# Second GAT layer: where the first row tile's exponential is turned and split

**Profile.** The page is one execution under the profiler, slowest core; times in us unless marked ns, Lnnn a source line. Parts: engine busy times, 40 slices in busy tenths (PEclk is TensorE's granted clock), DMA queues, the critical chain, the costliest instruction groups (busy, mean ns, idle before and its releaser), DMA issues.

```text
span 1198.1 us, 20786 instructions
## 1 busy us (share of the span) xinstructions
PE 1083.9 (90%) x7873; PEld 909.4 (76%) x7873; DVE 993.6 (83%) x1698; ACT 655.0 (55%) x1070; POOL 147.6 (12%) x155
## 2 busy tenths in 40 slices
PE   5988669988888988699999999999979999999996
PEld 2543546666666666599999899999978888788885
DVE  6888899999999999796785699999897765277864
ACT  6443789999998999522300276676711311232431
POOL 1000000000000000000028020120510015321111
PEclk9999779999999999899999999999989999999998
DMA  4011302020202020552244701203041114245111
GB/s 139 27 53 52 132 1 87 1 87 1 87 2 87 6 87 1 190 187 95 79 128 140 252 28 38 79 2 117 26 176 59 36 66 176 69 146 186 66 64 49
DMA packets 39858, 98.94 MB, mean 83 GB/s; under 512 B 4467, under 2 KB 17147, under 8 KB 39765
## 3 DMA queue, kind: packets, MB, share of 16 engines
q1 hardware_dynamic: 39766, 97.66, 23.8%
HBM read 70.74 MB, written 26.90 MB: 81 GB/s over the span
## 4 chain that ended last, share of the span: by engine, by line
PE 60%; DVE 25%; issue 10%; ACT 3%; DVEq 1%; POOL 1%; DMA 1%; POOLq 0%; ACTq 0%
PE psum L921 14%; PE psum L1004 13%; DVE R L1534 12%; PE psum L969 11%; PE psum L1032 9%; DVE R L1520 6%; PE psum L954 3%; PE psum L700 3%; PE psum L985 1%; DVE LC L1498 1%; PE psum L804 1%; DVE R L1400 1%; PE psum L1015 1%; DVE R L1399 1%; ACT R L1153 1%
## 5 line engine op out<-in xcount | busy, mean ns | idle before, releaser
L863 PE MATMUL psum<-ident,R 128*128 128x128 f32 (+3 forms) x1200 | 158.8, 281 | 49.9 <-ACT R L1153 49.5
L863 PEld LDWEIGHTS psum<-ident,R 128*128 128x128 f32 (+3 forms) x1200 | 129.1, 143 | 90.9 <-ACT R L1153 80.7
L1534 DVE CUSTOM_DVE_ANT_0 R<-R,LC 128x1250 f32<-128x1250 f32 x120 | 175.4, 1463 | 0.0
L1153 ACT ACTIVATE R<-R,row_max 128x1250 f32<-128x1250 f32 x120 | 161.4, 1345 | 5.5 <-DVE row_max L1534 4.0
L877 PE MATMUL psum<-R 128*64 128x256 f32 (+3 forms) x1200 | 148.5, 386 | 0.0
L1169 ACT COPY R<-psum 128x1280 f32<-128x1280 f32 x120 | 143.3, 1194 | 1.5 <-PE psum L863 1.5
L921 PE MATMUL psum<-w_hi,x1T_hi 128*128 128x256 f32 (+1 forms) x480 | 136.0, 283 | 2.2 <-issue 1.5
L921 PE MATMUL psum<-w_lo,x1T_hi 128*128 128x256 f32 (+1 forms) x480 | 135.0, 281 | 0.0
L921 PE MATMUL psum<-w_hi,x1T_lo 128*128 128x256 f32 (+1 forms) x480 | 134.8, 281 | 0.0
L1520 DVE SCALAR_TENSOR_TENSOR R<-R 128x1250 f32<-128x1250 f32 x80 | 122.1, 1526 | 0.0
L1980 POOL TENSOR_TENSOR rstd<-rstd,minus_half 128x1 f32<-128x1 f32 (+1 forms) x40 | 32.0, 801 | 720.0 <-DVE rstd L1547 720.0
(11 more groups left out here) (223 smaller groups left out, 2613.1 us busy)
## 6 DMA issues: line engine op xcount, KB each, us to landing
R<-rows_spill SPq DMA_DIRECT2D x20, 625.0 KB, 5.3
rowbuf<-rows_spill SPq DMA_DIRECT2D x14, 625.0 KB, 5.1
lc_spill<-LC SPq DMA_DIRECT2D x9, 625.0 KB
LC<-lc_spill SPq DMA_DIRECT2D x9, 625.0 KB, 5.9
res_spill<-colbuf SPq DMA_DIRECT2D x36, 128.0 KB, 2.0
R<-res_spill SPq DMA_DIRECT2D x9, 512.0 KB, 3.5
R<-in_x_dram SPq DMA_DIRECT2D x1, 3456.0 KB
res_spill<-R SPq DMA_DIRECT2D x9, 384.0 KB
```

The costliest lines, as they stand in the source:

```text
L863: last = e.transpose(turn0[r % 2][0:m, s, 0:n_dst], ring[0:n_dst, r % RING0, s * P:s * P + m], ident[0:n_dst, 0:n_dst])
L1153: e.activation(ring[0:m, r % RING0, :], ring[0:m, r % RING0, :], ACT.Exp, bias=row_max[0:m, r % RING:r % RING + 1], scale=-1.0, accum_out= ...
L1534: e.tensor_tensor_reduce(slot, slot, LC[0:m, i, :], 1.0, MIN_CEILING, ALU.add, ALU.min, row_max[0:m, r % RING:r % RING + 1]).then_inc(S.le ...
```

**Old kernel.**

| what | number |
|---|---|
| profiled execution, its own time | 1199.95 us |
| its span | 1198.1 us |
| granted TensorE clock, mean | 0.976 of full speed |
| TensorE matmul busy | 1083.9 us (90%) |
| VectorE busy | 993.6 us (83%) |
| ScalarE busy | 655.0 us (55%) |
| chain that ended last | TensorE 60%, VectorE 25%, issue 10% |
| TensorE lines on that chain | L921 14%, L1004 13%, L969 11%, L1032 9%, L954 3% |
| VectorE between 684 and 695 us, one start to the next | leaky L1673 1.43, rest L1700 1.40, least L1683 1.38, both reciprocals 0.28 us |
| ScalarE `exp1` L1233 | 1.34 us each |
| TensorE in the attention stage, per unit | L969 3.59 us, L954 1.09 us |

**Reference program.**

```python
xl = (x @ W).reshape(n, heads, out_ch)            # 1250 x 768 by 768 x 1024
alpha_src = einsum('nhc,hc->nh', xl, a_src); alpha_dst = einsum('nhc,hc->nh', xl, a_dst)
e = leaky_relu(alpha_src[src] + alpha_dst[dst], 0.2)
e = exp(e - segment_max(e, dst)[dst])
out = segment_sum(xl[src] * (e / segment_sum(e, dst)[dst]), dst) + bias
h = relu(layer_norm(out)) + (h0 @ Wr1 + br1)      # the residual product, also 768 x 1024
```

**Modification.** TensorE turns unit 0 between the product units (7,8) and (6,9) instead of after (7,9). On VectorE the subtraction of unit 0 (`rest_exp1(0)`) moves from behind `leaky1(2)` to the end of the work of unit (7,8), before the residual sum of (6,9). The first head's subtractions 5 to 9 (`rest_xl_first`) move from behind the residual sum of (7,9) to behind that of (6,9). The wait before turning unit 1 asks for all residual sums but two instead of all. Two functions are defined earlier; they are otherwise the same.

```diff
 (TensorE)
             def turn_exp1(r):
...
                 if r == 1:
-                    e.wait_ge(S.res1, XLS1)
+                    e.wait_ge(S.res1, XLS1 - 2)
...
             for p, step in enumerate(order1):
                 gemm1(p)
...
+                if step == (BLOCKS1 - 1, NT - 2):
+                    turn_exp1(0)
...
-            turn_exp1(0)
             for r in range(ROWS1):
                 if r + 1 < ROWS1:
                     turn_exp1(r + 1)
 (VectorE)
                 if step == (BLOCKS1 - 1, 7):
                     leaky1(1)
                     least1(1)
-                if step[0] == BLOCKS1 - 1 and step[1] in (8, 9):
-                    for s in range(5 * (step[1] - 8), 5 * (step[1] - 7)):
+                if step == (BLOCKS1 - 1, NT - 2):
+                    for s in range(HT):
+                        rest_xl_first(s)
+                    rest_exp1(0)
+                if step == (BLOCKS1 - 2, NT - 1):
+                    for s in range(HT, NT):
                         rest_xl_first(s)
             leaky1(2)
...
-            rest_exp1(0)
             for r in range(ROWS1):
                 if r + 2 < ROWS1:
                     least1(r + 2)
```

More of the change, by code:

```diff
@@ L923, in gemm1, with turn_exp1 @@
                 last.then_inc(S.gemm1, 1)
+            def turn_exp1(r):
+                n_dst = rows[r % NT]
+                e.wait_ge(S.exp1, r + 1)
+                if r == 0:
+                    e.wait_ge(S.rowsT, 4 * NP)
+                if r == 1:
+                    e.wait_ge(S.res1, XLS1 - 2)
+                if r >= 2:
+                    e.wait_ge(S.et_lo, r - 1)
+                for s in range(NT):
+                    m = rows[s]
+                    last = e.transpose(turn1[r % 2][0:m, s, 0:n_dst], slot1(r)[0:n_dst, s * P:s * P + m],
+                                       ident[0:n_dst, 0:n_dst])
+                last.then_inc(S.turned1, 1)
             e.wait_ge(S.kept0, ROWS0)
@@ L1695, in recip1 @@
                 e.reciprocal(to, to).then_inc(S.recip1, 1)
[L1697 to L1701, removed]
             def h_stats(i):
@@ L1739, in one_more_edge, with rest_exp1 @@
                                        op0=ALU.mult, op1=ALU.add).then_inc(S.lc1, 1)
+            def rest_exp1(r):
+                w = rows[r % NT]
+                e.wait_ge(S.et_hi, r + 1)
+                e.tensor_tensor(et_lo[r % 2][:, :, 0:w], turn1[r % 2][:, :, 0:w], et_hi[r % 2][:, :, 0:w].bitcast(F32),
+                                ALU.subtract).then_inc(S.et_lo, 1)
             scored = DOTS1_EARLY
```

**After the run.** About level: a run takes 0.23% less time than it did.

The changed kernel takes 1197.26 us (median of 19 executions, 1195.04 to 1199.82), the kernel before on the same chip 1199.52 (19 executions, 1197.38 to 1203.4). The ratio is 0.9977, 95% interval 0.9968 to 0.9985: 0.23% faster, or 2.8 us (1.8 to 3.8) of 1198.7; the two medians differ by 2.3 us. The predicted 1196.8 us is 0.5 us under the median and the range 1195.8 to 1198.3 holds it; it was 1.9 us taken from 1198.7, while the kernel before now took 1199.52. The likeliest class was "within 0.2%"; 0.23% lies just outside it, and the interval spans that bound.

The account below looks back on a forecast made before the run. TensorE's idle 2.84 us before the first attention product, released by VectorE's late subtraction, was taken as the bound; it would start 2.8 us early, about 1.9 remaining: 1198.7 - 1.9 = 1196.8 us, between 1195.8 and 1198.3.

Parts of the forecast that it names:

- The likeliest class: Whole kernel: measured time within 0.2% of the kernel before, chance 0.73.
- That the first product starts 2.8 us early: First attention product on TensorE: starts at about 685.0 instead of 687.81, once VectorE's subtractions and the turns are done earlier.
- about 683.9: TensorE, end of the old stage: the last products end there, 1.1 us later than before.
- That not all of this lasts, since VectorE's queue holds the second product: Second attention product: VectorE's subtraction for tile 1 is done at 690.6, so it starts at 690.8 instead of 692.77.
- The two short waits I named: TensorE before the second attention product: idles about 0.4 us for tile 2's exponential and again for tile 1's subtraction.
- That 1.9 us remain: At the second attention product: about 1.9 us of the first product's 2.8 us stay as gain.
- That from there the gain is neither lost nor raised: After the second product: TensorE stays slower (4.68 us a row tile, VectorE about 4.4), so the gain holds to layer's end.
- The way to slower that I named: Last products end 1.1 us later; if the moved subtraction also waits longer, VectorE's queue runs late: 1199.8 us.
- The chances: Whole kernel: faster by over 0.2% 0.22, within 0.2% 0.73, slower 0.05.

**Why the prediction was right, and what it left out.**

**Main cause.** The time fell because VectorE's idle time ahead of the last residual sum was filled with work that had stood behind it: five subtractions of the first head (1.68 us) and the split of unit 0, which is VectorE's subtraction for it (1.4 us). VectorE's wait ahead of that sum was 1.70 us and is gone; one of 0.25 us for the copy of unit 0 came in its place. That makes 1.45 us. It is not the 3.1 us that were moved, since the sum itself starts 1.51 us later: 6.66 us behind ScalarE's exponential of unit 1, and 5.15 before. Counted from that exponential, which the change cannot move, the subtraction of unit 1 started after 11.64 us instead of 13.09, the second attention product after 13.17 instead of 14.85, and the end of the four heads (ScalarE's copy of the last unit) came 1.66 us earlier (185.73 against 187.39). Before, the late start of the first product set the second; after, the subtraction of unit 1 does. The pieces bear it out: with only the five subtractions moved that last distance fell by 1.07 us; with only turn and split moved by 0.40; with the turn moved and nothing taken out of VectorE's queue it grew by 2.62, and the kernel was slower (ratio to before 1.0019, 1.0009 to 1.0028). So the early turn costs time by itself; it pays only in that it lets the split be done early.

**That the first product starts 2.8 us early.** It was 3.1: 7.06 us behind the exponential of unit 1, the mark from here on, against 10.14 before. Of the 0.27 us between the first product as reckoned (685.0, 7.33 behind the mark) and as measured, 0.18 lies in the end of the last products: "about 683.9" takes it at 682.8 before the change, and the timeline has the next turn at 682.62. The other 0.09 is the turn of unit 1, reckoned at 1.1 us and measured at 1.01 start to start. Nothing hung on it.

**That not all of this lasts, since VectorE's queue holds the second product.** Right for the kernel after, and close in size. I reckoned the second product at 13.13 us after the mark (690.8 less 677.67); it was 13.17. The two short waits I named, of about 0.4 us each, came: 0.63 us for the exponential of unit 2 and 0.33 for the subtraction of unit 1. In the Trainium skill, "Trainium Architecture — The Big Picture", section "Inside one NeuronCore", each engine has its own instruction stream and they meet only through semaphores; by that rule an engine's order matters where another waits on it, and the trace agrees, with 2.84 us of wait turned into 0.96.

**That 1.9 us remain.** The term mis-sized is the start of the second product before. I took 692.77 from the chain of waits; the timeline has the first matmul of that product at 692.52. Read in one view on both sides the gain is 1.68 us, and 1.9 was 0.2 too much.

**That from there the gain is neither lost nor raised.** To the end of the four heads it was so (1.66 of 1.68). From the mark to the end of the span two executions of before took 520.43 us each and two of after 519.09 and 518.91: 1.3 to 1.5 us are left, so 0.1 to 0.3 went later on. In all traces VectorE kept the same distance from the copy of the last unit, to 0.02 us, for 31 us more. By 38 us it was 0.2 us late in one of the two traces after, and 0.4 in the one with only turn and split moved, which had no gain left at the end of its span (520.53). Between lies a stretch in which TensorE's granted clock differs from trace to trace. The windows view (start and end, length, busy time and count of TensorE's matmuls, its weight loads, VectorE, ScalarE, GpSimd, granted clock, DMA share, GB/s), 14 to 18 us behind the copy, before, then in the trace after that was late, then with turn and split alone:

```profile
879.06:883.06 4.00, 4.00 (x29) 3.88 (x27) 3.90 (x9) 0.47 (x1) 0.55 (x1) 0.77 0.37 120
```

```profile
874.94:878.94 4.00, 4.00 (x24) 4.00 (x23) 3.90 (x9) 0.10 (x1) 0.55 (x1) 0.61 0.40 108
```

```profile
876.56:880.56 4.00, 4.00 (x22) 4.00 (x21) 3.90 (x9) 0.00 (x0) 0.55 (x1) 0.55 0.38 116
```

The lower the clock, the fewer matmuls; that this is where the 0.2 and the 0.4 us went fits, and is not shown. In the other trace after (0.67, 26 matmuls) nothing was late there.

**What I left out: the clock.** The timed ratio gives 2.8 us (1.8 to 3.8), more than the traces' 1.3 to 1.5; a second set of 10 executions of the changed kernel gave a ratio of 0.9970 (0.9955 to 0.9984). The idle stretch of 2.84 us ahead of the first attention product did not only cost its length. In one of three traces of the kernel before, the granted clock behind it was 0.58 over four microseconds (near 1.2 GHz for most of them, of the two levels 1.2 and 2.4), the first product took 5.02 us instead of 3.70, and all that follows came 1.33 us later. After the change the longest wait there is 0.63 us, and in both its traces the clock there was 1.00 and the distance 185.73. So in these traces the change removed the stretch and with it this cost.

How often before has it was not counted, so that it accounts for the whole excess is argued, not shown; at one in three it would add 0.4 us, and if always 1.3 to 1.4. Where the stretch was 1.76 us long, with only the five subtractions moved, the trace had a clock of 1.00 behind it, and the ratio of 0.9990 (1.2 us, 0.1 to 2.4) does not exceed the 1.0 us that its trace gains to the end of the span. The times may point to something more as well: 4 of 19 executions before took over 1202 us, and none of the 19 after took over 1199.82, a tail longer than one such loss above the median of 1199.52.

In the Trainium skill, "TensorE: Matmul & The Clock Gate", section "Part 1: The HAM clock gate (the "warmup" mystery)", the gate sets TensorE's clock by how busy it has been recently, to one of these two levels, and the number of matmuls at the lower one at a kernel's start differs between runs of one kernel. The traces show such a difference in the middle of one: the same 2.84 us of idle, and a clock of 1.00 in two executions and 0.58 in the third.

**The way to slower that I named.** It was that the last products, ending 1.1 us later, would make VectorE's queue late. That happened where the subtractions were not moved: with the turn alone the first product started 1.10 us late. I priced that at 1199.8 us, 1.1 over before; the measured ratio of 1.0019 is 2.3 us (1.1 to 3.4), and in its trace the granted clock behind the idle stretch of 3.93 us was 0.51, which cost a further 1.49 us.

**The chances.** I gave 0.73 to "within 0.2%" and 0.22 to faster; 0.23% faster was measured. The term left out, the clock behind the idle stretch, added to the gain in one of three traces of before, and the chances did not allow for it. That the time came so near the forecast owes something to luck: the gain by the traces (1.3 to 1.5 us) is smaller than the 1.9 us forecast and the one by the timed executions (2.8) larger, and the kernel before took 0.8 us more than the 1198.7 from which the forecast was counted.

**What to carry to other kernels.**

Where one stage hands over to the next, list the work that each engine's program has behind the last unit of the old stage, and move what is ready into that engine's own waits ahead of it; moving only the producer's part adds to the path. Judge such a change by distances from a mark that it cannot move, both read in the same view: the spans here differed by 3.8 us, of which 2.46 arose ahead of the change, where two executions of one kernel lay 3.28 apart. And count an idle stretch of TensorE of a few microseconds at more than its length, since the clock behind it may be half in some executions: 1.33 us here, in one of three.

**What the runs showed of the hardware.**

The same instruction stream with the same wait of 2.84 us ahead of a product had a granted clock of 1.00 behind it twice and 0.58 once; after 3.93 us of wait it was 0.51 and then 0.50 for the first 3 us, in the one trace there is. The matmuls of the attention product (128 x 256 out) followed each other at 0.12 us at the full clock and at 0.21 at the lower. And the upstream part of one kernel, unaltered, reached the mark at 675.21 us in one execution and at 678.49 in another, while 185.73 us behind the mark repeated to 0.01.
